# Linear attention: tokens and weights read turned from DRAM, block boundary and opening reordered

**Trace summary.** One profiled execution on the slowest core, in us unless ns is written; L12 is line 12 of the kernel. 1 busy time (PEld: TensorE's weight loads), 2 busy tenths in 40 slices (PEclk: granted clock), 3 DMA queues, 4 the chain that ended last, 5 costly groups with the idle time before them and its releaser, 6 DMA issues.

```text
span 1611.4 us, 24158 instructions
## 1 busy us (share of the span) xinstructions
PE 1504.2 (93%) x9681; PEld 1037.7 (64%) x9681; DVE 1031.6 (64%) x1993; ACT 722.7 (45%) x1005; POOL 341.0 (21%) x256
## 2 busy tenths in 40 slices
PE   7899999999999988899999999987889999988998
PEld 5677777777777765344554555455656666556887
DVE  3335455454645365978778777843899888646665
ACT  3333333333333322977786787742233343442333
POOL 0011112120211122000000000000466767750001
PEclk9999999999999999999999999988899999999999
DMA  6011120202030150001100110022100000000112
GB/s 227 27 49 38 65 78 26 78 26 86 17 102 3 56 183 20 27 12 42 53 27 27 53 53 1 1 66 83 34 1 1 0 1 1 0 1 27 53 53 79
DMA packets 43483, 71.51 MB, mean 44 GB/s; under 512 B 7035, under 2 KB 14715, under 8 KB 43244
## 3 DMA queue, kind: packets, MB, share of 16 engines
q1 hardware_dynamic: 43372, 69.97, 13.0%
HBM read 44.80 MB, written 25.17 MB: 43 GB/s over the span
## 4 chain that ended last, share of the span: by engine, by line
PE 60%; issue 22%; DVE 10%; POOL 4%; ACT 3%; SPq 1%; DMA 1%; DVEq 0%; POOLq 0%; ACTq 0%
PE psum L142 12%; PE psum L143 11%; PE psum L144 11%; PE psum L1322 5%; PE psum L614 2%; PE psum L629 2%; PE psum L640 2%; PE psum L635 2%; PE psum L649 2%; DVE c_mx L1238 2%; PE psum L991 2%; PE psum L984 1%; PE psum L1300 1%; PE psum L653 1%; PE psum L644 1%
## 5 line engine op out<-in xcount | busy, mean ns | idle before, releaser
L984 PE MATMUL psum<-early,high 128*128 128x512 fp8e4 x1024 | 235.5, 381 | 13.6 <-DVE low_r L956 6.3
L984 PEld LDWEIGHTS psum<-early,high 128*128 128x128 fp8e4 x1024 | 98.0, 98 | 134.9 <-DVE low_r L956 7.7
L406 POOL TENSOR_TENSOR rms<-ms,mhalf 128x16 f32<-128x16 f32 x32 | 94.7, 2958 | 409.5 <-DVE ms L476 409.5
L1177 POOL TENSOR_TENSOR c_ls<-c_ls,c_pr 128x512 f32<-128x512 f32 (+2 forms) x136 | 161.0, 1184 | 63.9 <-ACT c_pr L1214 55.0
L1214 ACT ACTIVATE c_pr<-c_sc 128x512 f32<-128x512 f32 (+2 forms) x144 | 85.5, 594 | 173.9 <-DVE c_sc L1258 158.7
L142 PE MATMUL psum<-Qh,Kh 128*128 128x512 f32 (+1 forms) x272 | 144.0, 529 | 1.7 <-DVE Ql_r L1531 1.7
L1322 PE MATMUL psum<-c_pr,V 128*128 128x512 f32 (+2 forms) x288 | 138.9, 565 | 3.9 <-ACT c_pr L1214 3.8
L1258 DVE TENSOR_TENSOR c_sc<-psum,c_mb 128x512 f32<-128x512 f32 (+2 forms) x144 | 92.1, 641 | 45.0 <-PE psum L144 33.3
L991 PE MATMUL psum<-high,b_act 128*128 128x512 fp8e4 x512 | 115.2, 379 | 0.0
L565 ACT ACTIVATE early<-psum 128x512 f32<-128x512 f32 x64 | 38.2, 598 | 160.2 <-PE psum L144 160.2
L142 PE MATMUL psum<-early_r,high_r 128*128 128x512 f32 x256 | 106.4, 415 | 3.3 <-DVE early_r L439 3.3
(11 more groups left out here) (243 smaller groups left out, 3356.4 us busy)
## 6 DMA issues: line engine op xcount, KB each, us to landing
low<-x_dram SPq DMA_DIRECT2D x9, 1024.0 KB, 5.6
xs<-in_L_attn_x SPq DMA_DIRECT2D x8, 1024.0 KB, 7.6
wst<-in_L_ffn_w_gating SPq DMA_DIRECT2D x16, 512.0 KB, 4.2
x_dram<-xs SPq DMA_DIRECT2D x7, 1024.0 KB, 4.9
x_dram<-low SPq DMA_DIRECT2D x5, 1024.0 KB, 4.3
wst<-in_L_ffn_w_linear SPq DMA_DIRECT2D x16, 256.0 KB, 4.4
high<-x_dram SPq DMA_DIRECT2D x4, 1024.0 KB, 6.9
out<-high SPq DMA_DIRECT2D x4, 1024.0 KB, 4.3
```

Source lines behind the costliest of these rows:

```text
L406: nc.gpsimd.tensor_tensor(rms[:, :], ms[:, :], const["mhalf"][:, 0:H], ALU.pow).then_inc(*done)
L984: last = t.matmul(out[:, h, :], w8g[:, tile + k, (2 * m + h) * P:(2 * m + h + 1) * P], x8[:, u, k, :], start=k == 0, stop=k == DC - 1)
L1177: nc.gpsimd.tensor_tensor(ls[:, i % 2, q0:], ls[:, i % 2, q0:], pr[:, g % SLOTS, q0:], ALU.add).then_inc(*L.done(*name))
```

**Old kernel.**

| what | value |
|---|---|
| time, median of 3 runs | 1613.18 us (1610.87 to 1614.51) |
| the profiled execution: its own time | 1613.11 us |
| its span in the trace | 1611.4 us, mean granted clock 0.981 |
| PE (TensorE matmul) busy | 1504.2 us, 93% |
| VectorE, ScalarE, GpSimd busy | 1031.6, 722.7, 341.0 us |
| stretch 0 to 32 us: PE busy, granted clock, DMA share | 23.91 us, 1.00, 0.82 (286 GB/s) |
| stretch 32 to 72 us | 35.80 us, 0.91, 0.09 |
| stretch 134 to 196 us (about one block of stage A) | PE 61.99, VectorE 28.69, ScalarE 22.08 us |
| stretch 196 to 500 us | PE 303.96, VectorE 159.75, ScalarE 102.58 us |
| token transposes on PE, 0 to 400 us (96 of them) | 12.4 us |
| Wo transposes on PE (16), four at a time among the K projections | 2.4 us |
| a projection matmul, 128x512, from its start to its end | 0.39 us; one starts every 0.23 us |

**Task.**

```python
q, k, v = proj(wq), proj(wk), proj(wv)            # x @ w.T, 16 heads of 32
q = (q @ fq1_w.T + fq1_b) * (q @ fq2_w.T + fq2_b)
k = (k @ fk1_w.T + fk1_b) * (k @ fk2_w.T + fk2_b)
kv = cumsum over chunks of k^T v, shifted by one chunk
o = qc @ kv + tril(qc @ kc^T) @ vc
o = o * rsqrt(mean(o * o) + EPS) * norm_w         # per head
x1 = layernorm(x + o @ wo.T)
```

**Modification.**

- The host lays out tokens and the four projection weights turned, and the small weights of the feature maps as one tile of 128x133. The kernel loads them so. All transposes of tokens, weights and small weights are gone from TensorE; ScalarE and VectorE split from SBUF in place of PSUM. The tokens as they were are still loaded, for the residual alone (two buffers, not three), and the turned tokens have one buffer more.
- In the steady order ScalarE's token splits of the next block come behind the last V projection of this one, VectorE's behind the last `oT` of the block; `y(p, 2)` (output projection) is put ahead of `r(p, 3)` (output transposes), and `oT(p, 3)` behind `s(b, 0)`.
- In the opening, Wq and the tokens come in quarters, with a semaphore each; the four Q projections of block 0 run together, quarter by quarter of the contraction, in banks 0 to 3. The weight splits of K and V come ahead of them in the lists of ScalarE and VectorE, V's projections come ahead of K's.

```diff
-    RING = 3
+    RING = 2
+        xt = s.sb("xt", [P, DC, BT], F32)
...
-        def front(b):
-            w = [[("w", n, k) for k in range(DC)] if b == 0 else [] for n in range(4)]
-            proj = [[(kind, b, m) for m in range(DC)] for kind in "qkv"]
-            q, k, v = proj
-            if b == 0:
-                q = [x for pair in zip(q, w[1]) for x in pair]
-                k = [x for pair in zip(k, w[3]) for x in pair]
-            return (w[0] + [("x", b, c) for c in chunks] + [("small", 0)] * (b == 0) + q + w[2] + [v[0], ("q1", b), v[1], ("q2", b)]
-                    + k + [v[2], ("k1", b), v[3], ("k2", b)])
+        def front():
+            w = [[("w", n, k) for k in range(DC)] for n in range(4)]
+            x = [("x", 0, k) for k in range(DC)]
+            q, k, v = [[(kind, 0, m) for m in range(DC)] for kind in "qkv"]
+            both = [job for pair in zip(w[0], x) for job in pair]
+            k = [job for pair in zip(k, w[3]) for job in pair]
+            return (both + [("xl", 0)] + w[1] + w[2] + q + [v[0], ("q1", 0), v[1], ("q2", 0), v[2], v[3]] + k
+                    + [("x", 1, m) for m in range(DC)] + [("xl", 1), ("k1", 0)])
...
-            jobs = [("x", f), ("r", p, 3), ("y", p, 2), ("q", f, 0), ("kt", b, 0), ("q", f, 1), ("oT", p, 3), ("s", b, 0), ("q", f, 2), ("y", p, 3),
...
+            n = i + 1
+            if i == 1:
+                jobs = [("q", 1, 0), ("k2", 0), ("q", 1, 1), ("q", 1, 2), ("kt", 0, 0), ("s", 0, 0)]
+            else:
+                jobs = [("y", p, 2), ("r", p, 3), ("q", f, 0), ("kt", b, 0), ("q", f, 1), ("s", b, 0), ("oT", p, 3), ("q", f, 2), ("y", p, 3)]
...
+                     ("v", f, 3), ("x", n, 0), ("x", n, 1), ("x", n, 2), ("x", n, 3), ("s", b, 3), ("st", b, 3), ("y", b, 1), ("oT", b, 2),
+                     ("xl", n), ("o", b, 3)]
...
+        pe_order = [x for x in order if x[0] not in ("w", "x", "xl")]
...
+            for k in range(DC):
+                sp.dma_start(nat[0][:, k, :], a["wq_turned"][:, k, :]).then_inc(first_in[k], 16)
+                sp.dma_start(xt[:, k, :], a["x_turned"][0][:, k, :]).then_inc(first_in[k], 16)
+            weight(1, "wk_turned")
+            sp.dma_start(small[:, 0:4 * DK + 5], a["small"]).then_inc(small_in, 16)
+            weight(2, "wv_turned")
+            weight(3, "wo_turned")
...
+                if i == 0:
+                    load_turned(1)
+                    for b in range(RING):
+                        load(b)
+                elif i + 1 < NB:
+                    load_turned(i + 1)
...
+                    else:
+                        out, src = xh[:, c, :], xt[:, c, :]
+                        if b:
+                            act.wait_ge(xt_in, 16 * b)
+                            wait_for(act, 0, (M, ("v", b - 1, CH - 1)))
+                    nc.scalar.activation(out, src, func, **kw).then_inc(*done)
...
+                if (kind, b) == ("q", 0):
+                    if m == 0:
+                        for k in range(DC):
+                            wait_for(pe, 0, (V, ("xl", 0, k)))
+                            for n in range(DC):
+                                cols = slice(n * P, (n + 1) * P)
+                                done = split3(t, bank[n][:, :], wh[:, 0, k, cols], wl[:, 0, k, cols], xh[:, k, :], xl[:, k, :], k == 0, k == DC - 1)
...
-                if kind == "w":
-                    if m == 0:
-                        pe.wait_ge(w_in[b], 16)
-                    wait_for(pe, 0, *needs)
-                    for n in range(DC):
-                        done = t.transpose(out[:, n * P:(n + 1) * P], nat[b][:, n, tokens], ident[:, :])
-                elif kind == "x":
-                    wait_for(pe, 0, *needs)
-                    if m == 0:
-                        pe.wait_ge(x_in[b % RING], 16 * (b // RING + 1))
-                    for c in chunks:
-                        done = t.transpose(out[:, c * P:(c + 1) * P], xs[:, b % RING, c, tokens], ident[:, :])
```

More of the change, by code:

```diff
@@ L212, in stage_a @@
         nat = [qf[:, 1, :, :], kf[:, 1, :, :], vv[:, 1, :, :], sm[:, 1, :, :, :].rearrange("p g k t -> p g (k t)")]
-        fqn = tt[0:DK, 0, 0:4 * DK].rearrange("e (n d) -> e n d", n=4)
-        fqr = tt[0:DK, 1, :].rearrange("e (n g d) -> e n g d", n=4, g=G)
-        rows, rowr = tt[0:5, 2, 0:DK], tt[0:5, 3, 0:G * DK].rearrange("e (g d) -> e g d", g=G)
         fqw = small[:, 0:4 * DK].rearrange("p (n d) -> p n d", n=4)
@@ L224, in stage_a @@
         x_in = [s.sem(f"a_x_in{n}") for n in range(RING)]
+        first_in = [s.sem(f"a_first_in{k}") for k in range(DC)]
+        xt_in = s.sem("a_xt_in")
         w8_in = s.sem("a_w8_in")
@@ L227, in stage_a @@
         stored = s.sem("a_stored")
-        pro_pe = s.sem("a_pro_pe")
         pro_dve = s.sem("a_pro_dve")
@@ L253, in iteration @@
-            mine = {"x": f, "q": f, "k": f, "v": f, "q1": f, "q2": f, "k1": f, "k2": f}
+            n = i + 1
[3 more added lines that the diff above has]
+                jobs = [("y", p, 2), ("r", p, 3), ("q", f, 0), ("kt", b, 0), ("q", f, 1), ("s", b, 0), ("oT", p, 3), ("q", f, 2), ("y", p, 3)]
+            jobs += [("st", b, 0), ("kt", b, 1), ("q", f, 3), ("v", f, 0), ("q1", f), ("o", b, 0), ("v", f, 1), ("q2", f), ("r", b, 0),
+                     ("k", f, 0), ("s", b, 1), ("st", b, 1), ("kt", b, 2), ("k", f, 1), ("o", b, 1), ("oT", b, 0), ("k", f, 2), ("r", b, 1), ("y", b, 0),
+                     ("s", b, 2), ("st", b, 2), ("kt", b, 3), ("k", f, 3), ("oT", b, 1), ("o", b, 2), ("k1", f), ("v", f, 2), ("k2", f), ("r", b, 2),
+                     ("v", f, 3), ("x", n, 0), ("x", n, 1), ("x", n, 2), ("x", n, 3), ("s", b, 3), ("st", b, 3), ("y", b, 1), ("oT", b, 2),
+                     ("xl", n), ("o", b, 3)]
@@ L254, in iteration @@
+            mine = {"x": n, "xl": n, "q": f, "k": f, "v": f, "q1": f, "q2": f, "k1": f, "k2": f}
             jobs = [x for x in jobs if (x[1] < NB if x[0] in mine else x[1] >= 0) and x[1] < NB]
-            return [("x", f, k) for k in chunks if f < NB] + [x for x in jobs if x[0] != "x"]
-        order = front(0)
+            return jobs
+        order = front()
         for i in range(1, NB + 1):
@@ L271, in stage_a @@
                 act_order.append(("xh", b, c))
-                dve_order.append(("xl", b, c))
+                if b == 0:
+                    dve_order.append(("xl", b, c))
+            elif kind == "xl":
+                dve_order += [("xl", b, k) for k in range(DC)] * (b > 0)
             elif kind in ("q", "k"):
@@ L307, in stage_a @@
         L = Steps(s.sem("a_pool"), pool_order, 0)
-        M = Steps(s.sem("a_pe"), [x for x in order if x[0] != "small"], 0)
-        reader = {"w": (V, "wl"), "x": (V, "xl"), "q": (A, "qe"), "k": (A, "ke"), "v": (A, "v"), "kt": (A, "kt"), "st": (V, "kv"),
+        pe_order = [x for x in order if x[0] not in ("w", "x", "xl")]
+        M = Steps(s.sem("a_pe"), pe_order, 0)
+        reader = {"q": (A, "qe"), "k": (A, "ke"), "v": (A, "v"), "kt": (A, "kt"), "st": (V, "kv"),
                   "o": (A, "ot"), "r": (A, "rr"), "oT": (V, "ol"), "y": (V, "y")}
@@ L315, in stage_a @@
         turn = 0
-        for name in order:
+        for name in pe_order:
             kind, b = name[0], name[1]
-            if kind == "x":
-                w, use = name[2], (V, ("xl", *name[1:]))
-            elif kind in quad_reader:
+            if kind in quad_reader:
                 w = 0
@@ L323, in stage_a @@
                 use = (steps, (step, *name[1:], 1))
-            elif kind == "small":
-                w, turn, use = 4 + turn % 3, turn + 1, (V, ("small", 0))
+            elif (kind, b) == ("q", 0):
+                w, use = name[2], (A, ("qe", *name[1:]))
             else:
@@ L346, in weight, with load_turned @@
             def weight(n, w):
-                sp.dma_start(nat[n], a["L0_attn_" + w].rearrange("(t p) i -> p t i", p=P)).then_inc(w_in[n], 16)
+                sp.dma_start(nat[n], a[w]).then_inc(w_in[n], 16)
             def load(b):
                 sp.dma_start(xs[:, b % RING, :, :], a["x_blocks"][b]).then_inc(x_in[b % RING], 16)
[L352 to L362, removed]
+            def load_turned(b):
+                wait_for(sp, 0, (V, ("xl", b - 1, DC - 1)))
+                sp.dma_start(xt[:, :, :], a["x_turned"][b]).then_inc(xt_in, 16)
+            for k in range(DC):
[5 more added lines that the diff above has]
+            weight(3, "wo_turned")
             def rows_in(b, half):
@@ L386, in sync_engine @@
                 rows_in(i, 1)
-                if i >= 2 and i + 1 < NB:
+                if i >= 2:
                     sp.wait_ge(stored, 16 * (i - 1))
-                    load(i + 1)
+                    load(i)
                 rows_out(i, 1)
             sp.wait_ge(w8_moved, 64 * NB)
-            sp.wait_ge(stored, 16 * RING)
+            sp.wait_ge(stored, 16 * 3)
             load_next(sp)
@@ L415, in vector_engine @@
```

(83 more changed lines are left out.)

**Effect.** The edit saved 1.3% of the run time.

| | before | after |
|---|---|---|
| median | 1612.03 us (1610.29 to 1614.51, 4 runs) | 1590.41 us (1588.99 to 1593.78, 4 runs) |
| ratio | | 0.9868, 95% interval 0.9846 to 0.9890 |
| the profiled execution: own time, span, granted clock | 1613.11, 1611.4 us, 0.981 | 1593.78, 1592.0 us, 0.978 |

The kernel is 21.6 us faster by the medians (19.4 us by the two profiled spans), inside the forecast range and 4.4 us above the forecast. From the page of the kernel after: busy time, then the slices of TensorE and of its granted clock (40 slices of 39.8 us).

A forecast was written before the change was run, and what follows sets the result against it. The prediction took TensorE to bound stage A, idling for almost nothing from 134 to 560 us. Its terms, 12 + 1.6 + 5 + 8.4 = 27 us gained, gave 1586 us, 8 in 10 between 1578 and 1597 us.

The forecast's parts named there:

- Opening: Start of the kernel: first V projection comes earlier without transposes ahead, with Q begun on the first quarter; 12 us gained.
- 2 us were set aside for a low clock: Opening: about 2 us lost to a clock still low, with Q ending near 19.5 us.
- Rest of block 0 and the way into block 1: After the opening: 1.6 us from Wo transposes among the K projections, plus 5 us in block 1.
- the 5 us for block 1: Block 1: transposes, waits and slow Q shrink to a wait of about 3 us; gain 5 us.
- the Wo transposes: Among the K projections of the opening: their removal gives back about 1.6 us more.
- Steady blocks: Blocks 2 to 7: 1.8 us of token transposes go, 0.4 us given back; 1.4 us times 6, 8.4 us.
- The further 0.2 us: Blocks 2 to 7: part of the 0.4 us given back to waits for ol and behind a VectorE mask.
- later stages only start earlier: Later stages: they merely begin sooner; no gain or loss of their own in the sum.
- The feared way to the slower side: Bunched splits delay each block's projections 3 to 4 us, competing loads delay the opening, clock falls: about 1620 us; slower 0.02.

**Why the prediction was right, and what it missed.**

The forecast was 1586 us (1578 to 1597); 1590.4 us was measured. Its direction and most terms held.

**The main cause: TensorE bounds the first layer, and the change takes work and an opening away from it.** TensorE is busy 1483.7 us instead of 1504.2 us. With 16 dummy transposes put back into each of six blocks, the changed kernel took 1601.2 us instead of 1590.4 us; with the first Q projections held until all their splits were ready, 1597.1 us. These two steps, 10.8 and 6.7 us, are the larger part of the gain of 21.6 us: the bound engine returned the removed work, less the waits that it had covered, and the earlier start is kept to the end.

The terms below are read from the two profiled executions, as the distance between the same instructions in both.

**Opening: forecast 12 us, 11.3 us.** The first V projection moved from 31.39 to 20.05 us. Of the estimates on the way two were a little early and one a little high. The first quarter was to be split by 6 us, but ScalarE could start on it only at 5.59 us, and Q began at 7.60 us. Q was to end near 19.5 us and ended at 20.05 us. And 2 us were set aside for a low clock: the first seven matmuls came every 0.43 us instead of 0.23 us, about 1.4 us. With Q held for all quarters, V began 7.5 us later: starting by quarters carries about two thirds of this term. The first projection of the old kernel ran at the full rate in the execution that the forecast was read from; in an execution of that kernel with nothing but its drain reordered it did not, and V started at 33.16 us instead of 31.39 us. So this term is good to some 2 us, and its agreement to 0.7 us is in part luck.

**Rest of block 0 and the way into block 1: forecast 1.6 + 5 = 6.6 us, 4.6 us (from the first V projection to the first outputs of block 0).** The wait was rightly expected to stay, since the splits of block 1 still follow the last K projection: 0.78 + 2.65 us of idle time against 2.79 + 1.41 us before. Mis-sized was the 5 us for block 1. The rows it was read from have 2.79 us of waiting, 2.60 us of transposes and 1.41 us of waiting, 6.8 us; less a wait of 3 us that is 3.8 us, so 1.2 us more must have been counted on from the slow Q projection behind them. They did not come. The clock fell again in the wait, and the first Q projection of block 1 (12 matmuls) took 5.39 us, all of it at one matmul every 0.43 us, against 4.70 us before, when nine of the twelve were slow. From the last projection matmul of block 0 to the end of this Q projection it was 12.96 us before and 10.36 us after; but in the changed kernel one group of K's feature matmuls has moved into that stretch (1.07 us) and one behind it (1.27 us). By an estimate from these rows block 1 gave about 2.4 us and not 5, and the stretch ahead of it, with the Wo transposes, 2.2 us and not 1.6.

**Steady blocks: forecast 8.4 us, 8.6 us (from the first outputs of block 0 to those of block 6).** 1.8 us of transposes a block were taken away, and 0.17 us of waiting for the low part of the output's operand came; from start to start this wait costs 0.24 us, so the boundary gives 1.56 us. The further 0.2 us that the forecast set aside for a wait behind the mask did not show as a wait. Over a whole block the gain is 1.44 us, against the forecast's 1.4 us; the 0.1 us between 1.56 and 1.44 us was not followed up. With output transposes ahead of the output projection again in these blocks, the kernel took 1595.2 us: TensorE then waits 0.81 us a block, by the program's order for ScalarE's copy of the outputs. The transposes had covered that copy; without them the reordering is needed, and is worth 0.6 us a block.

**The drain: not in the sum, minus 5.1 us (from the first outputs of block 6 to the end).** This is the step that failed: "later stages only start earlier". The forecast looked at the new order only where projections stand around it. The last iteration of the first layer has none, and had no transposes to remove, so the same reordering is all cost there: the chain from the output transposes through a 2.9 us power on GpSimd to the next output projection starts 2.3 us later (4.16 us against 1.89 us after the outputs), a 2.35 us mask now goes ahead of the low part's subtraction, and TensorE waits 6.7 us in the two long waits instead of 3.1 us in one (and 0.17 us instead of 0.81 us ahead of them) and comes back at the low clock (granted 0.66 from 560 to 570 us). From the last outputs of block 6 to the next state update it was 18.6 us instead of 15.0 us. For these 3.6 us the order was shown to be the cause both ways: with the old order in the last iteration alone, the changed kernel's stretch fell to 14.94 us (its median by only 1.7 us, to 1588.75 us, inside the scatter); with the new order in the last iteration alone, the old kernel's stretch rose to 18.96 us and its time by 3.7 us, ratio 1.0018 (1.0009 to 1.0027). The rest, 1.4 us, is a spell of low clock some 10 us on, where two groups of attention matmuls take 1.78 and 1.94 us instead of 1.13 and 1.08 us. The new order seems to bring it in most executions: from the state update to the first transposes of the second layer it was 36.1 us in both traces with the old drain, and 37.6 to 37.9 us in five of the six with the new one. The sixth, the kernel with Q held, has 36.3 us, so the order does not bring it every time, and how it does was not tested.

The feared way to the slower side (projections held up 3 to 4 us in each block by the bunched splits, an opening that waits for competing loads) did not happen: in the changed kernel the wait of 0.17 us at each boundary is TensorE's only one from 70 to 545 us, and even with the splits put back at the block's head it waited 0.2 us more. In the opening ScalarE waited up to 1.55 us for a quarter, and TensorE, once started, not at all.

With the four terms measured, 11.3 + 4.6 + 8.6 - 5.1 = 19.4 us, the difference of the two spans. The medians differ by 21.6 us: the profiled execution of the changed kernel was the slowest of its four, which lie 5 us apart. The 27 us of the forecast were missed by 5.4 us by the medians and by 7.6 us by the traces: 5.1 us in the drain, 2.0 us around block 1 and 0.7 us in the opening, with 0.2 us won in the steady blocks.

**What to carry to other kernels.**

Where TensorE has no gaps, count what leaves it and expect it back, less the waits that it covered; so ask of each removed instruction whether it also covered a copy, and reorder there. An order tuned for a full pipeline is not the order for its ends: look at the first and the last iteration by themselves, where the work that hides a chain is missing. Keep the old order in the drain and the new one elsewhere: that was the fastest kernel timed here, 1588.75 us, if by no more than the scatter.

**What was not expected of the hardware.**

- **Transposes raise the clock, but it can fall again before they pay.** In the kernel before, TensorE did nothing but transposes from 6.14 us on (ahead of them stand two matmuls that end at 4.89 us): the first 16 took 3.65 us, the next 16 took 1.92 us, and the first projection matmuls at 14.04 us ran at the full rate, one every 0.23 us. With the transposes gone and Q held until 13.69 us, the matmuls came one every 0.43 us for 6 us. The profile grants a clock of 1.00 in all of these stretches, so the low level is read here from the distance between matmuls; the same 0.43 us comes with a granted 0.50 from 49 to 55 us of the changed kernel. The Trainium skill, "TensorE: Matmul & The Clock Gate", section "Part 4: PE-mode transpose", says that the full clock does not engage for transpose-mode work; these fp32 transposes show the contrary, and the measurement decides. Whether the gain reaches the work behind them is another matter. In the kernel before with the new drain alone, which has the same opening, the transposes sped up too (3.67 us, then 2.47 us), but behind a wait of 1.60 us the projections ran slow until 18 us, at a granted 0.50 from 15 to 17 us:

```profile
6.50 3.67 PE L595 MATMUL psum<-ident,qf 128*128 128x128 f32 x16 [1.60 <-DMA qf<-in_L_attn_wq]
...
14.44 0.75 PE L142 MATMUL psum<-early_r,high_r 128*128 128x512 f32 x1 [1.60 <-DVE early_r L441]
14.99 0.63 PE L143 MATMUL psum<-early_r,high_r 128*128 128x512 f32 x1
```

- **The same kernel has executions some 4 us apart, and the clock goes with it.** After the first state update of the drain all eight kernels do the same work, and it took 1020.0 us (mean granted clock of the execution 0.982) to 1024.6 us (0.979) in the profiled executions. In seven runs of the kernel before on one chip, the granted clock was 0.983 in the shortest (1610.0 us) and 0.980 in the longest (1614.7 us). What moves the clock was not tested. An effect of 4 us in one stage is clear in the landmarks of two traces and needs ten runs in the medians.
